# Layer norm in two slots, x's first chunks one at a time, and casts of W1 behind wq3's and wv's loads

## The edit

Factors and statistics of a chunk change places: the statistics of the chunk of slot m are made in slot m - 1 (`LN_STAT`), and its factors come first in slot m; before the tile loop, VectorE now makes chunk 2 and the statistics of chunk 3 after the tables of sine and cosine. ScalarE takes the root of the next chunk at the end of a slot, where it took that of the slot's own chunk at its beginning. The load of x's chunk 1 waits until chunk 0 has landed, that of chunk 2 until chunk 1 has. Cast batch 0 waits for 14 normalised chunks and for x's last chunk, where it waited for 16 chunks; batch 1 waits for 17 tiles of q and not 19; batch 2 waits until `wq`'s fourth group has landed, and batches 3 and 4 are issued when `wv` has landed.

```diff
--- before.py
+++ after.py
@@ -123,6 +123,8 @@
 
 LN_TR = {m: m + 2 for m in range(6)} | {9 + 2 * k: 8 + k for k in range(8)}
 LN_PREP = {m: m + 3 for m in range(5)} | {6 + 2 * k: 8 + k for k in range(8)}
+
+LN_STAT = {m - 1: c for m, c in LN_PREP.items() if m >= 1}
 
 
 
@@ -345,7 +347,12 @@
                          ).then_inc(d_sm, 16)
             sy.dma_start(out=xa[0], in_=x_h[0:128, :]).then_inc(d_xa[0], 16)
             for c in range(1, 16):
-                if c >= 3:
+                if c == 1:
+
+                    sy.wait_ge(d_xa[0], 16)
+                elif c == 2:
+                    sy.wait_ge(d_xa[1], 16)
+                else:
                     sy.wait_ge(s_ln, c - 2)
                 sy.dma_start(out=xa[c % 3], in_=x_h[c * 128:(c + 1) * 128, :]
                              ).then_inc(d_xa[c % 3], 16)
@@ -436,9 +443,10 @@
             g.wait_ge(d_kv, 32)
             load_halves(wq[1], wq_h[1], d_wq[1])
 
-            g.wait_ge(s_ln, 16)
+            g.wait_ge(s_ln, 14)
+            g.wait_ge(d_xa[0], 16 * 6)
             cast_batch(0)
-            g.wait_ge(s_Q, 19)
+            g.wait_ge(s_Q, 17)
             cast_batch(1)
             g.wait_ge(s_Q, QEND[0] + 1)
             load_halves(wq[0], wq_h[2], d_wq[2])
@@ -446,13 +454,12 @@
             load_cast(wk, wk_h, d_wk)
             g.wait_ge(s_Q, QEND[1] + 1)
             load_halves(wq[1], wq_h[3], d_wq[3])
-            g.wait_ge(s_Q, 34)
+            g.wait_ge(d_wq[3], 32)
             cast_batch(2)
-            g.wait_ge(s_Q, 40)
-            cast_batch(3)
             g.wait_ge(s_Q, QEND[2] + 1)
             load_cast(wv, wv_h, d_wv)
-            g.wait_ge(s_Q, 53)
+            g.wait_ge(d_wv, 16)
+            cast_batch(3)
             cast_batch(4)
             g.wait_ge(s_Q, 57)
             g.memset(vt[0][:, :, :, 128:129], 1.0).then_inc(s_ones, 1)
@@ -538,13 +545,10 @@
                 v.tensor_copy(view(ln1T, c * 2048, [[1, 1024]]), bankh[6]).then_inc(s_lE, 1)
 
             stats(0)
+            factors(0)
             stats(1)
-            factors(0)
-            stats(2)
             factors(1)
             ln_copy(0)
-            factors(2)
-            ln_copy(1)
 
             v.wait_ge(s_sin, 2)
             v.tensor_copy(view(sk, 0, [[1, 256]]), tb_s)
@@ -639,18 +643,23 @@
                     for kind, i in TAT.get(it, []):
                         key_copy(i)
 
+            stats(2)
+            factors(2)
+            ln_copy(1)
+            stats(3)
             v.wait_ge(s_cst, 2)
             for m, (kind, n) in enumerate(TILES):
+
                 if m in LN_PREP:
-                    stats(LN_PREP[m])
+                    factors(LN_PREP[m])
+                if m in LN_STAT:
+                    stats(LN_STAT[m])
                 if kind == "q":
                     if n >= QKV0:
                         key_steps(its_of(n)[0:2])
                     q_post(n)
                     if n >= 2:
                         q_copy(n - 2)
-                if m in LN_PREP:
-                    factors(LN_PREP[m])
                 if m in LN_TR:
                     ln_copy(LN_TR[m])
                 if kind == "q":
@@ -782,13 +791,14 @@
                              ).then_inc(s_lF, 1)
 
             root(0)
+            apply(0)
             root(1)
-            apply(0)
-            root(2)
             apply(1)
             ln_copy(0)
+            root(2)
             apply(2)
             ln_copy(1)
+            root(3)
 
             def key_part(it):
                 if it in KB:
@@ -818,8 +828,6 @@
                              ).then_inc(s_qsd, 1)
 
             for m, (kind, n) in enumerate(TILES):
-                if m in LN_PREP:
-                    root(LN_PREP[m])
                 if kind == "l":
                     latent_copy(n)
                 else:
@@ -834,6 +842,8 @@
                     apply(LN_PREP[m])
                 if m in LN_TR:
                     ln_copy(LN_TR[m])
+                if m in LN_STAT:
+                    root(LN_STAT[m])
                 if kind == "q" and n >= QKV0:
                     key_part(its_of(n)[2])
                     key_part(its_of(n)[3])
```

## The program it belongs to

```python
x = x + attn(layernorm(x))        # x: (8, 2048, 2048) f32, one batch element per core
x = x + ffn(layernorm(x))

# attn: 16 heads of 128, latent of 512
q = rope(rmsnorm((x @ wq).reshape(b, s, 16, 128)))       # rope on the first 64 of 128
latent = x @ w_kv_down
v = latent @ wv
k = rmsnorm(rope_on_first_half(concat(latent @ w_k_rope, latent @ w_k_nope)))
out = causal_softmax(q @ k.T / sqrt(128)) @ v
return out @ wo

# ffn: 2048 -> 8192 -> 2048
h = x @ W1.T
a = gelu(clip(round(h / 0.1), -32768, 32767) * 0.1)
return a @ W2.T
```

## Baseline

| | |
|---|---|
| time, median of 3 | 2956.96 us (2953.51 to 2966.66) |
| the profiled execution: its own time, and the span of its slowest core | 2953.78 us, 2952.2 us |
| spans of the 8 cores | 2941.9 to 2952.2 us |
| mean granted TensorE clock, share of full speed | 0.991 to 0.993 |
| busy share of the span: TensorE, VectorE, ScalarE, GpSimd | 94%, 34%, 26%, 8% |
| chain that ended last: TensorE, ScalarE, VectorE, issue | 85%, 5%, 4%, 3% |
| DMA's busy share, 20 to 80 us and 400 to 450 us | 0.91 to 1.02, 0.25 |

### One profiled run, no edit

How to read it: one execution, slowest core, us unless ns; L and a number is a source line. 1 busy time by engine, 2 the same in 40 slices (tenths; PEclk the granted TensorE clock), 3 DMA queues, 4 the chain that set the end, 5 groups by cost and what they waited for, 6 DMA issues and landing times.

```text
span 2952.2 us, 43603 instructions; the slowest of 8 cores (2941.9 to 2952.2 us)
## 1 busy us (share of the span) xinstructions
PE 2782.9 (94%) x15104; PEld 1354.1 (46%) x15104; DVE 996.8 (34%) x2470; ACT 760.8 (26%) x1640; POOL 226.1 (8%) x369
## 2 busy tenths in 40 slices
PE   4999878888888999999999999999999999999999
PEld 2444335554555444444444444444444444444444
DVE  5545467767662444333000333000333000333000
ACT  4533337776777111211000111000111000111000
POOL 0011024343420000000000000000000000000000
PEclk9999989999999999999999999999999999999999
DMA  8379948999996343645665545665545665545563
GB/s 193 123 86 136 115 65 122 109 108 110 110 146 126 134 144 116 212 155 167 179 191 176 163 154 164 183 191 174 164 151 165 184 192 172 164 151 169 180 194 99
DMA packets 109841, 445.47 MB, mean 151 GB/s; under 512 B 13632, under 2 KB 13888, under 8 KB 101440
## 3 DMA queue, kind: packets, MB, share of 16 engines
q1 hardware_dynamic: 90000, 335.65, 35.9%
q0 software_dynamic: 9984, 90.19, 24.8%
q10 hardware_dynamic: 9648, 16.85, 1.6%
HBM read 499.25 MB, written 100.66 MB: 203 GB/s over the span
## 4 chain that ended last, share of the span: by engine, by line
PE 85%; ACT 5%; DVE 4%; issue 3%; DVEq 1%; DMA 1%; another core or an unknown queue 1%; POOL 0%; ACTq 0%; SPq 0%; POOLq 0%
PE b L1137 30%; PE b L1109 30%; PE b L1062 7%; PE b L916 6%; ACT pt L848 3%; PE b L1015 3%; PE b L1034 2%; PE b L953 2%; PE b L942 2%; PE b L902 1%; DMA xa<-x 1%; ACT sqj L813 1%; PE b L972 1%; DVE bn L524 1%
## 5 line engine op out<-in xcount | busy, mean ns | idle before, releaser
L1137 PE MATMUL b<-wr,act 128*128 128x512 bf16 x4096 | 884.7, 379 | 0.0
L1109 PE MATMUL b<-qT,wr 128*128 128x512 bf16 x4032 | 870.9, 379 | 0.0
L1137 PEld LDWEIGHTS b<-wr,act 128*128 128x128 bf16 x4096 | 400.8, 98 | 483.3
L1109 PEld LDWEIGHTS b<-qT,wr 128*128 128x128 bf16 x4032 | 394.5, 98 | 475.5
L865 ACT ACTIVATE act<-t 128x512 bf16<-128x512 f32 x256 | 161.3, 630 | 1383.0 <-DVE t L737 1383.0
L848 ACT ACTIVATE pt<-b,nb 128x512 bf16<-128x512 f32 (+3 forms) x640 | 369.6, 621 | 106.6 <-PE b L1015 99.7
L732 DVE TENSOR_SCALAR t<-b 128x512 f32<-128x512 f32 x256 | 177.1, 692 | 555.4 <-PE b L1109 555.4
L754 DVE TENSOR_TENSOR xr<-b,xr 128x512 f32<-128x512 f32 x64 | 44.3, 692 | 837.3 <-PE b L1137 837.3
L1015 PE MATMUL b<-qT,kT 128*128 128x512 bf16 (+3 forms) x640 | 221.4, 349 | 40.7 <-ACT pt L848 26.7
L916 PE MATMUL b<-wq,ln1T 128*128 128x512 bf16 x1024 | 242.3, 391 | 0.0
L1034 PE MATMUL b<-v,pt 128*128 128x129 bf16 x2176 | 226.4, 221 | 9.5 <-DVE pt L688 5.5
(11 more groups left out here) (120 smaller groups left out, 1460.3 us busy)
## 6 DMA issues: line engine op xcount, KB each, us to landing
wr<-w2b SPq DMA_DIRECT2D x256, 512.0 KB, 4.4
wr<-w1b SPq DMA_DIRECT2D x252, 512.0 KB, 4.1
w1b<-w1p POOLq DMA_DIRECT2D x64, 512.0 KB, 33.4
w2b<-w2p POOLq DMA_DIRECT2D x64, 512.0 KB, 33.2
xa<-x SPq DMA_DIRECT2D x16, 1024.0 KB, 7.9
xd<-x SPq DMA_DIRECT2D x16, 1024.0 KB, 5.9
x2s<-xd SPq DMA_DIRECT2D x16, 1024.0 KB, 3.9
xr<-x2s SPq DMA_DIRECT2D x64, 256.0 KB, 4.6
```

The costliest lines, as they stand in the source:

```text
L1109: mm = t.matmul(bank[4 * (tb % 2) + fc % 4], wt[:, dc * 128:(dc + 1) * 128], qT[:, dc, tb * 512:(tb + 1) * 512], start=(dc == 0), stop=(dc ...
L1137: return t.matmul(bank[b0 + tcl], act[:, col, tcl * 128:(tcl + 1) * 128], wt[:, fs * 512:(fs + 1) * 512], start=(fc == 0), stop=(fc == 63))
```

## Forecast, written ahead of the run

The prediction took TensorE to set the time, so its waits in the first 450 us counted: 19.7 (wv) + 8 (front) + 2 (layer-norm tail) is about 30 us, so 2957 becomes 2927 us, range 2912 to 2945.

## Timing with the edit

The kernel now needs 1.5% less time.

The changed kernel takes 2916.03 us where the kernel before took 2958.16 us in the same comparison: 0.9854 of the time, 95% interval 0.9825 to 0.9882, some 42 us less. Ratios, and the time given for the casts alone, leave out executions in which whole dies ran slower; the other times are medians of all executions, which these raise by at most 3.4 us. The forecast was 2927 us (2912 to 2945), a gain of 30. The profiled execution took 2915.35 us, its slowest core (now core 5) 2913.8 us.

A forecast was written before the change was run, and what follows sets the result against it.

The forecast's parts named there:

- The three terms of the forecast: TensorE's wait for wv, 19.7 us; the front, 8 kept of 11 us; the layer norm's tail, 2 us.
- The wait for wv: As the first keys are made, TensorE waits 19.7 us behind two W1 cast batches; all 19.7 us counted as removed.
- The start: At the front, with factors before chunk 2's statistics, chunk 1's normalisation starts near 28.3, not 34.09: 5.8 us earlier.
- asking for x one chunk at a time: At the front, chunks 1 and 2 requested serially, 7.9 us each, with nearly full DMA, take back part; 8 of 11 kept.
- The first slots: After the start, statistics made a slot ahead shorten slots from 7.5 to 6.5 us; 5 slots give about 5 us.
- The tail of the layer norm: At the layer norm's end, TensorE's waits end earlier too; 2 us added.
- The slow end: Earlier casts still fill wv's queue, leaving the 19.7 us wait; x's serial requests delay the front 7.9 us: about 2965 us.

## Review

### Why the prediction held, and why it was 11 us too high

**The main cause.** The change saves some 42 us (2958.16 to 2916.03 us; ratio 0.9854, which allows 35 to 52 us), where 30 were forecast, mainly in two places that do not touch each other. About 20 us come from one batch of W1 casts that no longer stands ahead of wv's load on GpSimd's DMA queue: wv now lands 16.7 us after its issue and not 58.5. Another 12 to 14 us come from three slots near the end of the layer norm (tiles 16, 18 and 20), in which VectorE and ScalarE no longer wait for each other: TensorE's tiles 16 to 31, counted as in `TILES`, take 62.40 us and not 74.25. The front gives some 3 us more. The three terms of the forecast, 19.7, 8 and 2 us, measured 19.7, 3.1 and 11.9. The first was right; the second was 5 us too high and the third 10 too low, and that one hid half of the other is luck.

**The wait for wv: right, 19.7 us forecast.** With all casts put back at their old places, and the new layer norm kept, the kernel took 2935.82 us, with the wait at 14.6 to 19.4 us on all cores; with the casts alone moved in the old kernel, 0.69% (20 us) were gained. What decides is what is still queued when wv is issued. With about one batch still to land (seven to nine transfers) its load took 45.4 to 55.9 us, and landed 14.2 to 15.6 us behind the last of them; with nothing left in the queue it took 13.9 to 17.7 us. In the kernel before, the first of the two batches that the prediction names had all but drained by then: nine or ten transfers of their sixteen were left. The Trainium skill states (DMA: Bandwidth & Descriptors, section SWDGE vs HWDGE vs iDMA) that only one queue is allocated to the DMAs that GpSimd issues; the trace agrees, with a single software queue on the page of the profile and these landing times. The new issue times of the earlier batches were a small part: with only the fourth batch back ahead of wv, the kernel took 2932.98 us and 16 of the 20 us were lost. That the price came out to the tenth is luck: 19.7 us is the wait of the slowest core, and in the median of the cores the wait was 17.4 us. The rest, to 19.7 us for the stretch from the first step of k to the first score, is slow matmuls: on core 1, after its wait, TensorE needed 1.87 us for wv's four and 3.51 us for the next eight of q, against 1.03 and 1.89 us a little later.

**The start: 5.8 us forecast, 0.6 us found.** The prediction had factors placed before the next statistics start the normalisation of chunk 1 earlier by 5.8 us, and kept most of that. The order does give it: with x's chunks asked for at once and the new order kept, chunk 1 was normalised from 24.35 us on in the median of the cores, where the kernel before had 29.48. But asking for x one chunk at a time took 5.0 us of it back (29.38 us after), more than was deducted for it. The other half of the error was to take the start of the first tile as set by chunk 1 alone, and to read it on the core that started last (38.10 us; the median of the cores is 34.02). The first tile also needs wq's first group, and in the kernel before GpSimd saw that land within 1 us of the first tile's start on every core (31.5 to 38.0 us). With x's chunks asked for at once, core 5 normalised chunk 1 from 24.02 us on and its first tile still started at 37.57, after 9.33 us of waiting for wq. Asking one at a time moves bandwidth from x to wq: GpSimd sees wq's first group at 29.67 instead of 37.75 us on that core, and chunk 1's statistics start at 26.60 instead of 20.23. The first tile then starts at 33.38 us in the median. This part was called a cost in the prediction; it is a trade, and of the 4.4 us that it wins at the first tile only 1.2 us, about the spread from run to run, are left at tile 16.

**The first slots: 5 us forecast, about 2.5 us found.** From the first tile to tile 16 the cores took 85.9 us before and 83.4 after. The order itself is worth about what was forecast: with the old order in the first slots alone, tile 16 came 4.3 us later, at 121.12 us, and that is later than in the kernel before (119.90). So something else in the new front may take about 1 us back, perhaps the new order ahead of the tile loop, which no run tried alone; but in four runs with the same code up to there tile 16 started between 115.71 and 116.78 us, so 1 us at this place is hardly more than their spread. The forecast's 6.5 us a slot was not reached (7.3 us, where it was 7.9 before), and the rows show a freed VectorE waiting for x: 15.7 us between 20 and 80 us on core 5, 6.6 of them for chunk 1, against 6.4 in all before, with DMA's busy share at 0.94 and 0.97. That the arrival of x through a full DMA is what binds there is read from these waits, and was not tried by giving DMA less to do.

**The tail of the layer norm: 2 us forecast, 12 us found.** This is the term that was mis-sized, by 10 us. The chain of statistics, root, the query's root and factors was seen, but priced only in the first slots, where x arrives late. In tiles 20 to 23, with x long there, it was the limit: 14.15 us for two tiles, where TensorE needs 8.25, so these two turns cost 11.8 us. Tiles 16 to 31 went from 74.25 to 62.40 us. With the old order put back in the last three slots alone the stretch was 74.25 us again, and the kernel took 2930.13 us, 0.48% (14 us) of the gain lost. The Trainium skill says (Trainium Architecture — The Big Picture, section Inside one NeuronCore) that each engine has its own instruction stream and that they synchronise only through semaphores. The trace agrees, and shows the price: ScalarE took its instructions in their order, so a small root placed ahead of the query's squares held them for statistics that they do not need (before, on core 1, the tile was complete at 139.8 us, and its squares began at 142.56, right behind the root).

**The slow end: not met.** The forecast's way to 2965 us needed wv still queued behind casts, and x's requests delaying the front by a load. The first did not happen. The second did, by 5.0 us at chunk 1's normalisation, but wq's earlier landing more than made up for it at the first tile. After the first score both kernels take the same time to the end (2538.7 and 2539.1 us), so the casts moved behind wv cost nothing later.

### What to carry to other kernels

A queue that carries both loads someone waits for and bulk work with no reader near should get the bulk after the load has landed; one batch ahead of one load raised its landing from 16.7 to 54.0 us and cost 16 us here. When two engines each do two things for one slot, lay out one turn in time, engine by engine, and add the pieces that cannot overlap. Where that sum (14.15 us) exceeds the bottleneck engine's own turn (8.25 us), moving the small producer into the slot before can win the difference, here 5.9 us in each of two turns; count only the turns in which the bottleneck engine really waits, and look whether the input is already there. Before pricing an earlier start, list everything that the first consumer waits for, on every core, and not only what the slowest core's trace names.

### What the runs showed of the hardware

After some pauses of a few us TensorE ran a whole tile at a lower rate, and after pauses of the same length on another core it did not. Two cores of the kernel before, in the same place of the program (timeline of TensorE, core 5 and then core 7):

```profile
142.85 0.38 PE L926 MATMUL b<-ident,qn 128*128 128x128 bf16 x4 [2.32 <-DVE qT L593]
143.07 5.30 PE L916 MATMUL b<-wq,ln1T 128*128 128x512 bf16 x16
149.94 1.05 PE L885 MATMUL b<-ident,lna 128*128 128x128 bf16 x16 [1.57 <-DVE ln1T L538]
```

```profile
143.00 0.38 PE L926 MATMUL b<-ident,qn 128*128 128x128 bf16 x4 [2.33 <-DVE qT L593]
143.22 3.62 PE L916 MATMUL b<-wq,ln1T 128*128 128x512 bf16 x16
150.09 1.05 PE L885 MATMUL b<-ident,lna 128*128 128x128 bf16 x16 [3.26 <-DVE ln1T L538]
```

The slow tile is 1.68 us longer, and the next wait is 1.69 us shorter: while VectorE and ScalarE set the turn, the lower clock cost nothing, and tiles 16 to 31 took 74.25 and 74.26 us on these cores. Behind the wait for wv, where TensorE itself was late, the slow matmuls added some 2.5 us. In the run with the old order in the last slots the granted clock was 0.68 over such a tile (140.00 to 145.30 us on core 3) and 1.00 over the tile before it. Of the two levels, 1.2 and 2.4 GHz, the matmul times (of q's matmuls before, 634 ns the longest and 379 ns the median) go with the lower and the higher.

The cores of one execution are not alike at the start. In the kernel before the first tile started between 32.47 and 38.10 us, with the same program, while tiles 16 to 31 agree within 0.3 us on six of the eight cores; a figure of the first 40 us read on one core can be 4 us off the median.
